# A graph-attention layer on one core: the numerator in two passes over halves of i, with early ranks and a one-hot sort

## The chip, the cores and the metric

The kernel runs on 1 core of one Trainium2 chip. The metric is the device time of one execution in microseconds (us). The engines are TensorE (PE; PEld is its weight load), VectorE (DVE), ScalarE (ACT), GpSimd (POOL) and SyncE (SP), and 16 DMA engines that all queues share. PSUM has 8 banks of 512 f32 columns.

## The reference

All tensors are f32, N = 2048 nodes, F = 128 features.

```python
h = maximum(layernorm(x), 0)                       # (N, F)
XW = h @ W
s_col, s_row = XW @ a[0, :F], XW @ a[0, F:]
den = exp(leaky_relu(s_row[:, None] + s_col[None, :], 0.01))     # (N, N), row k, column j
num = A @ den                                      # A is adj, (N, N)
att = where(num != 0, den / num, 0)                # row i, column j
out = x + A @ (att @ XW)
```

A full `A @ den` would be 2048 x 2048 x 2048. The kernel avoids it: `den[k, j]` is a maximum of two products, each of a factor of k by a factor of j, and which of the two wins depends only on whether s_row[k] + s_col[j] is positive. With the columns j sorted by s_col, each k changes side inside exactly one block of 128 sorted columns. In every other block its row of the sum is one of two running totals.

## The kernel before, in words

**Preparation.** `A` is loaded in 16 row tiles r of 128 x 2048 (1 MB each, L223, SP queue, a ring of 4 buffers), turned by PE (L335, 16 turns of 128 x 128 per tile) and copied by ACT from PSUM into `big` (L581), which then holds A-transposed: partition k, block t, column i. SP stores it to `adj_t_dram` (L232) in two halves of i, 8 pieces of 1 MB each, at most two pieces under way. Meanwhile PE makes XW and the two scores; DVE spreads s_col over all partitions (`c_diag` L705, PE L399, copies L710), takes the largest score (L712), and ranks every node by 16 compare instructions (L733, L738), whose counts over later tiles PE adds up (L420). POOL scatters a table (XW, scores, weight w) by rank to DRAM (L270) and loads it back sorted (L275).

**Slots.** From the ranks DVE works out for each node its block of columns and its place in one of 32 slots (L745 to L855). A slot is 126 rows of A-transposed, all of one block, plus 2 carry rows with the running totals. The carry rows are small matmuls over all of `big` (L449, folded by L469) and are stored behind the matrix (L617). DVE spreads the sorted w over partitions by `diag` (L861), PE (L475) and ACT (L620) into `w_bc`.

**Main loop.** For each slot s, POOL gathers its 128 rows of 2048 columns i from DRAM (1 MB, L283; slot 0 in two halves, L290) into a ring of 4. DVE makes its weights `den_now` (L872). PE runs four matmuls of 512 columns i (L504, L492), each into one PSUM bank, and DVE adds each to the numerator of its block J in `big` (L943, L882), which overwrites A-transposed there. Slots 0 to 15 only fill; slot 16 + J is the last one of block J. After it, per half of i, DVE multiplies numerator and att's numerator (scale, L890), ACT works out the inverse of the square in three steps (square, logarithm, exponential: L631, L634, L636), DVE multiplies both (att, L897) and PE adds att's product with sorted XW (L514), three slots behind. POOL copies that XW (L299). SP reloads the block of A-transposed behind it (L237). PE and DVE walk their lists in the order written, each step waiting on counters (semaphores); `num_done` counts PE's slot matmuls, `num_added` DVE's additions, `att_ok` the finished att halves.

**End.** PE turns the sums (L548), DVE multiplies (L972), and 64 matmuls of A with them follow (L566), each quarter with copy (L650), turn (L556), addition of x (L979) and store (L242).

## Time and profile before

| | |
|---|---|
| median of 3 runs | 361.23 us (359.96 to 362.61) |
| the profiled execution | 360.28 us |
| its span in the profile | 358.1 us |
| mean granted TensorE clock | 0.957 of full speed |
| first slot matmul | 116.48 us |
| first matmul of the last product (L566) | 297.3 us |
| bytes moved | 89.70 MB |

The page gives per engine the busy time and its share of the span. A timeline row is start, length, engine, line, operation, tiles, count and, in brackets, the idle time before it and what ended it. An f32 matmul shows as two records. A granted clock of 1.00 is 2.4 GHz, of 0.50 is 1.2 GHz.

### The profile page before, as it was taken

Reading aid. Unit: us, or ns where it says so; the run is one execution under the profiler, and the core shown is the slowest. Engines: PE = TensorE matmul, PEld = TensorE weight load, DVE = VectorE, ACT = ScalarE, POOL = GpSimd, SP = SyncE. Lnnn points to the kernel's source line nnn. Section 1 sums busy time; section 2 is a strip of 40 time slices with the busy share of each in tenths; the row PEclk is TensorE's granted clock in tenths of the full one; section 3 lists DMA queues with packets and bytes.
Section 4 is the critical chain, followed back from the end, with each engine's and each line's share of the span. In section 5 each row is a group of like instructions: output and inputs, shape, how many; then the busy total and the mean of one; then the engine's idle time right before and its main releaser. Section 6 shows DMA issues by size and latency. Waiting matters only on the chain.

```text
span 358.1 us, 4128 instructions
## 1 busy us (share of the span) xinstructions
PE 315.2 (88%) x1192; PEld 155.8 (44%) x1193; DVE 246.5 (69%) x427; ACT 153.1 (43%) x188; POOL 70.2 (20%) x82
## 2 busy tenths in 40 slices
PE   7999886297806999999949999999999989999995
PEld 2787775224202444444414444344444435444442
DVE  2971799889103788889999999999999973000001
ACT  1558796001304000000298888888899860000000
POOL 2000000377116223223220221342312000000000
PEclk9999998589967999999996999999999999999999
DMA  7988899999996889888861678767743477000002
GB/s 256 422 302 328 307 369 371 397 366 351 352 328 213 356 299 318 307 288 318 313 242 48 237 304 338 294 248 304 309 193 124 178 285 234 0 2 29 0 29 59
DMA packets 17875, 89.70 MB, mean 250 GB/s; under 512 B 1698, under 2 KB 3876, under 8 KB 9764
## 3 DMA queue, kind: packets, MB, share of 16 engines
q1 hardware_dynamic: 12276, 53.55, 40.5%
q0 software_dynamic: 5536, 35.70, 27.1%
q10 hardware_dynamic: 48, 0.26, 0.2%
q8 instruction: 8, 0.13, 0.1%
q14 instruction: 7, 0.06, 0.1%
HBM read 70.35 MB, written 19.16 MB: 250 GB/s over the span
## 4 chain that ended last, share of the span: by engine, by line
PE 41%; DVE 19%; issue 12%; POOL 5%; DVEq 4%; DMA 3%; ACT 3%; ACTq 0%; POOLq 0%
PE ps L492 19%; PE ps L566 15%; POOL table_dram L270 5%; DVE big L882 5%; DVE big L897 5%; DMA table<-table_dram 3%; PE ps L514 3%; DVE reg_w L733 3%; DVEq L876 3%; DVE reg_sq L733 3%; PE ps L475 2%; DVE den_now L738 1%; DVE reg_n L890 1%; PE ps L504 1%; ACT reg_sq L634 1%
## 5 line engine op out<-in xcount | busy, mean ns | idle before, releaser
L492 PE MATMUL ps<-ring,den_now 128*128 128x512 f32 x248 | 118.3, 604 | 6.5 <-DVE big L882 6.4
L882 DVE SCALAR_TENSOR_TENSOR big<-big,goes_on,ps 128x512 f32 (+1 forms) x98 | 82.0, 882 | 6.6 <-PE ps L492 5.6
L492 PEld LDWEIGHTS ps<-ring,den_now 128*128 128x128 f32 x248 | 46.5, 192 | 70.5 <-issue 47.5
L514 PE MATMUL ps<-big,xw_now 128*128 (+1 forms) x128 | 65.2, 604 | 1.4 <-DVE big L897 1.4
L631 ACT ACTIVATE reg_sq<-big 128x1024 f32 (+1 forms) x32 | 33.6, 1049 | 71.7 <-DVE big L882 70.2
L566 PE MATMUL ps<-big,ring 128*128 128x512 f32 x128 | 55.4, 592 | 0.0
L283 POOL DMA_INDIRECT ring<-adj_t_dram,slot_idx x31 | 31.2, 1006 | 103.8 <-PE ps L492 99.0
L897 DVE TENSOR_TENSOR big<-reg_n,reg_sq 128x1024 f32<-128x1024 f32 (+1 forms) x32 | 38.9, 1216 | 2.1 <-ACT reg_sq L636 2.0
L890 DVE SCALAR_TENSOR_TENSOR reg_n<-row_bc,w_inv,big 128x1024 f32<-128x1024 f32 x32 | 39.7, 1273 | 0.1
L979 DVE TENSOR_TENSOR ring<-ps,ring 128x512 f32<-128x512 f32 x4 | 2.8, 691 | 53.7 <-PE ps L556 53.7
L514 PEld LDWEIGHTS ps<-big,xw_now 128*128 128x128 f32 x128 | 24.7, 195 | 33.8 <-issue 31.6
L634 ACT ACTIVATE reg_sq<-reg_sq,eps_col 128x1024 f32<-128x1024 f32 x32 | 36.8, 1150 | 1.1
L581 ACT COPY big<-ps 128x512 f32<-128x512 f32 x64 | 32.5, 617 | 10.1 <-PE ps L335 10.1
L566 PEld LDWEIGHTS ps<-big,ring 128*128 128x128 f32 x128 | 24.1, 190 | 29.2 <-issue 28.9
L636 ACT ACTIVATE reg_sq<-reg_sq 128x1024 f32<-128x1024 f32 x32 | 33.8, 1057 | 1.1
L335 PE MATMUL ps<-ident,ring 128*128 128x128 f32 x256 | 30.8, 274 | 2.8 <-ACT big L581 1.8
L335 PEld LDWEIGHTS ps<-ident,ring 128*128 128x128 f32 x256 | 28.1, 141 | 5.4 <-issue 3.6
L650 ACT COPY ring<-ps 128x512 f32<-128x512 f32 x4 | 2.3, 586 | 59.2 <-PE ps L566 59.2
L270 POOL DMA_INDIRECT table_dram<-table,rank_u x16 | 17.8, 1110 | 26.1 <-DVE rank_u L748 21.5
L299 POOL TENSOR_SCALAR xw_now<-table 128x128 f32<-128x128 f32 x16 | 15.7, 984 | 16.8 <-PE ps L514 16.4
L872 DVE TENSOR_SCALAR den_now<-reg_w,slot_gp,slot_p 128x128 f32 x32 | 11.0, 342 | 7.2 <-issue 7.2
L475 PE MATMUL ps<-reg_sq,ones 128*128 128x512 f32 x8 | 5.4, 837 | 11.7 <-DVE reg_sq L861 11.7
(166 smaller groups left out, 204.9 us busy)
## 6 DMA issues: line engine op xcount, KB each, us to landing
ring<-in_adj SPq DMA_DIRECT2D x16, 1024.0 KB, 7.4
adj_t_dram<-big SPq DMA_DIRECT2D x16, 1024.0 KB, 6.7
big<-adj_t_dram SPq DMA_DIRECT2D x16, 1024.0 KB, 5.1
table<-table_dram POOLq DMA_DIRECT2D x1, 1048.0 KB, 12.0
out<-ring SPq DMA_DIRECT2D x4, 256.0 KB, 2.3
ring<-adj_t_dram,slot_idx POOLq DMA_INDIRECT x31, 6.7
table_dram<-table,rank_u POOLq DMA_INDIRECT x16, 5.7
adj_t_dram<-ring ACTq DMA_DIRECT2D x1, 256.0 KB, 7.6
```

The lines of the kernel that those rows point to most:

```text
L270: nc.gpsimd.indirect_dma_start(out=table_dram, out_offset=bass.IndirectOffsetOnAxis(ap=rank_u[:, t:t + 1], axis=0), in_=table[:, t, :], in ...
L335: last = nc.tensor.transpose(ps[:, C + g, k * P:(k + 1) * P], ring[:, r % RING, t * P:(t + 1) * P], ident[:])
L492: nc.tensor.matmul(ps[:, c, :], den_now[:, k, :], ring[:, k, c * CH:(c + 1) * CH], start=True, stop=True).then_inc(num_done, 1)
L514: nc.tensor.matmul(ps[:, C + c, :], xw_now[:, s, :], big[:, J, c * CH:(c + 1) * CH], start=False, stop=False, skip_group_check=True).then_ ...
L566: last = nc.tensor.matmul(ps[:, C + c, :], att_sum[:, t, :], big[:, t, c * CH:(c + 1) * CH], start=(t == 0), stop=(t == T - 1))
L581: nc.scalar.copy(big[:, g * G:(g + 1) * G, r * P:(r + 1) * P], ps[:, C + g, :].rearrange("p (k i) -> p k i", k=G)).then_inc(adj_sb, 1)
L631: nc.scalar.activation(half, big[:, J, h * H:(h + 1) * H], ACT.Square).then_inc(squared, 1)
L634: nc.scalar.activation(half, half, ACT.Ln, bias=eps_col[:, 1:2]).then_inc(logged, 1)
L636: nc.scalar.activation(half, half, ACT.Exp, scale=-1.0).then_inc(recip_ok, 1)
L882: V.scalar_tensor_tensor(out=part, in0=part, scalar=goes_on[:, bass.ds(s, 1)], in1=ps[:, c:c + n, :].rearrange("p b n -> p (b n)"), op0=AL ...
L890: V.scalar_tensor_tensor(out=scaled[:, half], in0=row_bc[:, half], scalar=w_inv[:, bass.ds(J, 1)], in1=big[:, J, half], op0=ALU.max, op1=A ...
L897: V.tensor_tensor(big[:, J, h * H:(h + 1) * H], scaled[:, h * H:(h + 1) * H], square[:, h * H:(h + 1) * H], ALU.mult).then_inc(att_ok, 1)
```

## The change

The order of the work is rewritten by hand on all engines.

- **Two passes.** A-transposed lies in two DRAM tensors, one for each half of i (1024 columns). A step g is one slot of one half: steps 0 to 31 are all slots of the first half, 32 to 63 those of the second. Each gather brings 128 rows of 1024 columns (0.5 MB) into a ring of 8. A step is two matmuls and one addition of 1024 columns. Block halves e = 0 to 15 (first half of i) are scaled at steps 16, 18, ... 46, one in two steps; e = 16 to 31 at steps 48 to 63, one a step. att follows two steps, the product three steps behind.
- **Stores.** The 8 stores of the first half are issued without a wait between them as soon as its columns are in `big`; the 8 of the second half behind them when all are. The loop waits for the first half alone; step 32 waits for the second.
- **Early ranks.** The spread of s_col needs no diagonal and stands ahead of the turns of tile 3 and of the row scores; the largest score is a POOL reduction over all partitions, spread by a matmul that PE waits for ahead of tile 7. Turns and counts stand in another order, and the ranks' follow-up stands ahead of the turns of tiles 14 and 15.
- **Sort.** The scatter and reload of the table are gone. POOL multiplies XW by w (2048 columns in one instruction) and stores it; from the ranks it makes 16 one-hot tiles `lo_hot`; 16 matmuls on PE sort w and the node numbers; XW is gathered by node number inside the loop. w is spread by 16 matmuls of 128 columns. Carries are matmuls of 256 columns in four quadrants, without a fold.
- **den on ACT.** The weights become relu(w * gp - p) on ACT, 6 steps ahead, once per step (64 in all; before 32 on DVE); the missing p is in the carries.
- **End.** The first half's sums are turned inside the loop. Three of the last products stand between the first quarters of the last matmuls.

```diff
+    def last_slot(e):
+        return e // T * S + T + e % T
+    def scale_step(e):
+        return 2 * e + T if e < T else S + e
+    def att_step(e):
+        return scale_step(e) + 2
+    def product_step(e):
+        return scale_step(e) + LAG
...
+            def store_piece(h, k):
+                t = k * PIECE_T
+                sp.dma_start(adj_t_rows[h][:, t:t + PIECE_T, :],
+                             big[:, t:t + PIECE_T, h * H:(h + 1) * H]).then_inc(adj_t_stored[h], 16)
+            sp.wait_ge(adj_sb, T // 2 * C)
             for k in range(PIECES):
-                half, t = k // (PIECES // 2), k % (PIECES // 2) * PIECE_T
-                if t == 0:
-                    sp.wait_ge(adj_sb, (half + 1) * T * C // 2)
-                if k >= 2:
-                    sp.wait_ge(adj_t_stored[k % 2], 16 * (k // 2))
-                sp.dma_start(adj_t_rows[:, t:t + PIECE_T, half * H:(half + 1) * H],
-                             big[:, t:t + PIECE_T, half * H:(half + 1) * H]).then_inc(adj_t_stored[k % 2], 16)
+                store_piece(0, k)
+            sp.wait_ge(adj_sb, T * C)
+            for k in range(PIECES):
+                store_piece(1, k)
...
+            for t in range(T - 1):
+                sp.wait_ge(att_used, (t + 1) * HC)
+                reload(0, t)
...
+            pool.wait_ge(nat_ok, 2)
+            nc.gpsimd.tensor_reduce(top[0:1, 0:1], s_nat[:], mybir.AxisListType.XYZWC, ALU.max).then_inc(max_ok, 1)
...
+            nc.gpsimd.tensor_tensor(table[:, :, 0:FO], table[:, :, 0:FO],
+                                    w_nat[:].unsqueeze(2).broadcast_to((P, T, FO)), ALU.mult).then_inc(xw_scaled, 1)
+            pool.wait_ge(xw_scaled, 1)
+            pool.dma_start(xw_dram.rearrange("(t p) f -> p t f", p=P), table[:, :, 0:FO]).then_inc(xw_stored, 16)
+            pool.wait_ge(lo_ok, 1)
             for t in range(T):
+                nc.gpsimd.tensor_scalar(lo_hot[:, t, :], iota_row, lo[:, t:t + 1], None,
+                                        ALU.is_equal).then_inc(lo_hot_ok, 1)
...
+            def gather(g):
+                h, s, k = g // S, g % S, g % HALF_RING
+                if g >= HALF_RING:
+                    pool.wait_ge(num_done, (g - HALF_RING + 1) * HC)
+                if g == HALF_RING - 1:
+                    pool.wait_ge(carry_stored[1], 64)
+                if g == S:
+                    pool.wait_ge(adj_t_stored[1], 16 * PIECES)
                 nc.gpsimd.indirect_dma_start(
-                    out=ring[:, s % RING, :], out_offset=None, in_=adj_t_dram,
-                    in_offset=bass.IndirectOffsetOnAxis(ap=slot_idx[:, s:s + 1], axis=0)).then_inc(
-                        gathered[s % RING], 16)
...
+            carries(0, 0, range(T))
+            pe.wait_ge(lo_hot_ok, T)
+            pe.wait_ge(sort_in_ok, 2)
+            for t in range(T):
+                last = nc.tensor.matmul(ps[:, 1, 0:2 * T], lo_hot[:, t, :], sort_in[:, t, :],
+                                        start=(t == 0), stop=(t == T - 1))
+            last.then_inc(sorted_done, 1)
             pe.wait_ge(adj_sb, T * C)
-            pe.wait_ge(weights_ok, 3)
...
+                for k in range(G):
+                    last = nc.tensor.matmul(ps[:, W_BANK[c], k * P:(k + 1) * P],
+                                            w_sorted[:, c * G + k:c * G + k + 1].broadcast_to((P, P)), ident[:],
+                                            start=True, stop=True, skip_group_check=True)
+                last.then_inc(w_bc_done, 1)
...
+            carries(1, 6, range(6, T))
...
+                pe.wait_ge(den_ok, g + 1)
+                pe.wait_ge(gathered[k], 16 * (g // HALF_RING + 1))
+                if g >= 2:
+                    pe.wait_ge(num_added, g - 1)
+                for c in range(HC):
+                    nc.tensor.matmul(ps[:, b + c, :], den_now[:, k, :], half_slots[k][:, c * CH:(c + 1) * CH],
+                                     start=True, stop=True).then_inc(num_done, 1)
+            def product(e):
+                h, J = e // T, e % T
+                if h == 0:
+                    pe.wait_ge(xw_gathered[J], 16)
+                if e == T:
+                    pe.wait_ge(carry_sb_ok, 2)
+                pe.wait_ge(att_ok, e + 1)
+                for c in range(HC):
+                    nc.tensor.matmul(ps[:, C + h * HC + c, :], table[:, J, 0:FO],
+                                     big[:, J, h * H + c * CH:h * H + (c + 1) * CH],
+                                     start=(J == 0), stop=(J == T - 1), skip_group_check=True).then_inc(att_used, 1)
...
+            e = 0
+            for g in range(STEPS):
+                slots(g)
+                while e < BLOCKS and product_step(e) <= g:
+                    product(e)
+                    e += 1
+                if g == product_step(T - 1) + 4:
+                    turn_sums(0)
...
+            store_carries(1, 6)
...
+            def den(g):
+                s, k = g % S, g % HALF_RING
+                if g >= HALF_RING:
+                    act.wait_ge(num_done, (g - HALF_RING + 1) * HC)
+                J = nc.scalar.value_load(block_int[0:1, s:s + 1], min_val=0, max_val=T - 1)
+                nc.scalar.activation(den_now[:, k, :], w_bc[:, bass.ds(J * P, P)], ACT.Relu,
+                                     bias=slot_np[:, s:s + 1], scale=slot_gp[:, s:s + 1]).then_inc(den_ok, 1)
...
+                V.scalar_tensor_tensor(out=part, in0=part, scalar=goes_on[:, s:s + 1],
+                                       in1=ps[:, b:b + HC, :].rearrange("p b n -> p (b n)"),
+                                       op0=ALU.mult, op1=ALU.add).then_inc(num_added, 1)
...
+            dve.wait_ge(exps_ok, 4)
+            dve.wait_ge(adj_t_stored[0], 16 * PIECES)
+            scales, atts = 0, 0
+            for g in range(STEPS):
+                if g == S:
+                    dve.wait_ge(adj_t_stored[1], 16 * PIECES)
+                add(g)
+                while atts < BLOCKS and att_step(atts) <= g:
+                    att(atts)
+                    atts += 1
+                while scales < BLOCKS and scale_step(scales) <= g:
+                    scale(scales)
+                    scales += 1
+                if g == product_step(T - 1) + 5:
+                    scale_sums(0)
+            while atts < BLOCKS:
```

PE between the carries and the first slots, before (L461 picks rows for the slots, L475 spreads w, L504 and L492 are slots):

```order
L449 MATMUL ps<-big,reg_n 32x512 x48
L461 MATMUL ps<-reg_sq,reg_w 128x96 x16
L449 MATMUL ps<-big,reg_n 32x512 x16
L469 MATMUL ps<-ring,fold 32x512 x4
L475 MATMUL ps<-reg_sq,ones 128x512 x4
L480 MATMUL ps<-den_now 128x512 x4
L504 MATMUL ps<-ring,den_now 128x512 x4
```

And now (L470 is the sort, L478 the pick, L487 the spread of w, L505 slots, L516 products):

```order
L456 MATMUL ps<-big,reg_n 32x256 x64
L470 MATMUL ps<-reg_sq,reg_w 128x32 x16
L456 MATMUL ps<-big,reg_n 32x256 x24
L478 MATMUL ps<-reg_sq,reg_w 128x96 x16
L487 MATMUL ps<-ident,w_sorted 128x128 x16
L456 MATMUL ps<-big,reg_n 32x256 x40
L505 MATMUL ps<-ring,den_now 128x512 x40
L516 MATMUL ps<-big,table 128x512 x2
L505 MATMUL ps<-ring,den_now 128x512 x4
```

The sort stands between the two carry groups, and 40 carry matmuls stand behind the spread of w. Two products stand behind every four slot matmuls.

DVE in one late slot before (L882 additions, L897 att, L890 scale):

```order
L882 SCALAR_TENSOR_TENSOR big<-big,goes_on,ps 128x1024
L895 ISA
L897 TENSOR_TENSOR big<-reg_n,reg_sq 128x1024
L880 REGISTER_ALU
L882 ISA
L882 SCALAR_TENSOR_TENSOR big<-big,goes_on,ps 128x1024
L895 REGISTER_ALU
L897 TENSOR_TENSOR big<-reg_n,reg_sq 128x1024
```

DVE in steps 17 and 18 now, and the block number's load of step 19 (L890 addition, L907 att, L899 scale):

```order
L890 SCALAR_TENSOR_TENSOR big<-big,goes_on,ps 128x1024
L884 TENSOR_LOAD block_int
L884 ISA x2
L890 ISA
L890 SCALAR_TENSOR_TENSOR big<-big,goes_on,ps 128x1024
L907 TENSOR_TENSOR big<-reg_n,reg_sq 128x1024
L899 SCALAR_TENSOR_TENSOR reg_n<-row_bc,w_inv,big 128x1024
L884 TENSOR_LOAD block_int
```

att and scale stand together behind the addition of the even step; the odd step has its addition alone.

## Rows read from the trace of the kernel before

**Rows 1.** the page's first part: busy us, share of the span, instructions

```profile
PE 315.2 (88%) x1192; PEld 155.8 (44%) x1193; DVE 246.5 (69%) x427; ACT 153.1 (43%) x188; POOL 70.2 (20%) x82
```

**Rows 2.** stretches: A:B length, busy us of each engine, PEclk, DMA share, GB/s

```profile
0.00:44.80 44.80, 40.57 (x263) 30.17 (x263) 25.82 (x87) 25.06 (x47) 1.97 (x15) 1.00 0.88 323
...
44.80:107.40 62.60, 38.45 (x374) 22.75 (x374) 43.48 (x126) 19.41 (x37) 20.28 (x19) 0.85 0.96 362
...
104.00:108.00 4.00, 0.00 (x0) 0.00 (x0) 0.42 (x2) 0.00 (x0) 1.01 (x1) 0.50 0.85 325
...
120.00:176.00 56.00, 55.84 (x131) 24.44 (x130) 48.97 (x82) 0.00 (x0) 15.34 (x17) 1.00 0.87 309
```

**Rows 3.** timeline of DVE: start us, us, line, operation, count, idle before

```profile
19.84 3.44 DVE L700 COPY table<-ps 128x390 f32<-128x390 f32 x6 [1.09 <-PE ps L380]
...
34.03 0.69 DVE L710 COPY reg_n<-ps 128x512 f32<-128x512 f32 x1 [8.21 <-PE ps L399]
...
41.79 2.35 DVE L733 TENSOR_SCALAR_CACHE_REDUCE reg_w<-reg_n,c_nat 128x2048 bf16<-128x2048 f32 x1
...
67.27 0.17 DVE L748 CAST rank_u<-rank 128x16 uint32<-128x16 f32 x1
...
81.16 2.29 DVE L827 TENSOR_TENSOR reg_w<-reg_n,xw_now 128x2048 f32<-128x2048 f32 x1
...
90.97 0.18 DVE L855 TENSOR_SCALAR goes_on<-goes_on 128x32 f32<-128x32 f32 x1
```

**Rows 4.** timeline of POOL

```profile
114.16 2.37 POOL L299 TENSOR_SCALAR xw_now<-table 128x128 f32<-128x128 f32 x4
...
276.45 1.37 POOL L299 TENSOR_SCALAR xw_now<-table 128x128 f32<-128x128 f32 x1 [5.68 <-PE ps L514]
```

**Rows 5.** timeline of PE; a record is one of two passes of an f32 matmul

```profile
50.80 1.95 PE L335 MATMUL ps<-ident,ring 128*128 128x128 f32 x16
...
86.04 3.81 PE L461 MATMUL ps<-reg_sq,reg_w 128*128 128x96 f32 x32 [2.05 <-DVE reg_sq L830]
...
108.53 5.42 PE L475 MATMUL ps<-reg_sq,ones 128*128 128x512 f32 x8 [11.69 <-DVE reg_sq L861]
...
116.48 3.67 PE L504 MATMUL ps<-ring,den_now 128*128 128x512 f32 x8 [1.67 <-issue]
```

**Rows 6.** groups of instructions, the whole span: busy us, mean ns, idle before

```profile
L492 PE MATMUL ps<-ring,den_now 128*128 128x512 f32 x248 | 118.3, 604 | 6.5 <-DVE big L882 6.4
...
L449 PE MATMUL ps<-big,reg_n 128*32 128x512 f32 x128 | 15.1, 626 | 0.0
```

**Rows 7.** the same view, shapes apart, DVE

```profile
L882 DVE SCALAR_TENSOR_TENSOR big<-big,goes_on,ps 128x1024 f32 x26 | 33.0, 1268 | 0.0
```

**Rows 8.** timeline of DVE in the late loop

```profile
182.23 1.21 DVE L897 TENSOR_TENSOR big<-reg_n,reg_sq 128x1024 f32<-128x1024 f32 x1
...
183.48 1.28 DVE L890 SCALAR_TENSOR_TENSOR reg_n<-row_bc,w_inv,big 128x1024 f32<-128x1024 f32 x1
...
184.68 1.22 DVE L897 TENSOR_TENSOR big<-reg_n,reg_sq 128x1024 f32<-128x1024 f32 x1
```

**Rows 9.** timeline of ACT

```profile
45.32 0.29 ACT L604 ACTIVATE gp_nat<-s_nat,shift 128x16 f32<-128x16 f32 x1
...
97.48 0.35 ACTq L617 DMA_DIRECT2D adj_t_dram<-ring  x1
...
353.31 0.58 ACT L650 COPY ring<-ps 128x512 f32<-128x512 f32 x1 [13.59 <-PE ps L566]
```

**Rows 10.** the page's groups, ACT's three steps of the inverse

```profile
L631 ACT ACTIVATE reg_sq<-big 128x1024 f32 (+1 forms) x32 | 33.6, 1049 | 71.7 <-DVE big L882 70.2
...
L634 ACT ACTIVATE reg_sq<-reg_sq,eps_col 128x1024 f32<-128x1024 f32 x32 | 36.8, 1150 | 1.1
...
L636 ACT ACTIVATE reg_sq<-reg_sq 128x1024 f32<-128x1024 f32 x32 | 33.8, 1057 | 1.1
```

**Rows 11.** view of the DMA issues: KB each, median us to landing

```profile
ring<-adj_t_dram,half_idx POOLq DMA_INDIRECT x2, 4.8
```

664 lines of the change are left out of this document (283 added, 381 removed).

## The prediction

> **What bounds the kernel now.** I read the page's first part, then the stretches, then the timelines of each engine. PE is busy for 315.2 us [rows 1]. The reader should see three stages.
>
> *To 116.5 us* the start of the slots is late. The DMA engines are busy for 0.88 and then 0.96 of the time [rows 2], but what ends last is a chain: the rank loop starts at 41.79, ranks are ready at 67.27, slot tables at 91.15 [rows 3], and then the sorted table has to come back; PE waits 11.69 us before the spread of w and starts slots at 116.48 [rows 5].
>
> *From 120 to 176* PE is busy for 55.84 of 56 us with slots while DMA moves 309 GB/s at a share of 0.87 [rows 2]: PE bounds, the gathers nearly do. 131 records in 56 us are 0.43 us each, so a matmul of 512 columns takes 0.86, a half step of two 1.72. (The mean of 604 ns [rows 6] overlaps the next one.)
>
> *After it* 64 slot and 64 product matmuls share PE with a DVE that has 3.65 us of work per block half: 1.19 for the addition (1.27 [rows 7], less the 0.08 by which neighbours overlap), 1.25 and 1.20 between starts for att and scale [rows 8]. Then 64 matmuls alone end the program.
>
> From the first slot matmul on, PE owes (64 slot steps + 32 products + 32 final pairs) x 1.72 = 220 us, before and after alike. Before, that stage took 358.1 - 116.5 = 241.6, so 22 us were waits and tail.
>
> **The change, part 1: when do slots start?**
>
> - *Rank loop.* Copies of the scores end at 19.84 + 3.44 = 23.3; the first column copy came only at 34.03 after an idle 8.21 [rows 3]. Now 16 matmuls of 128 columns (1.95 for 16 such records [rows 5], overlapping) run right behind them, four copies of 0.69 [rows 3] follow, no diagonal and no maximum. Start about 26.8, 15 us earlier.
> - *Its end* does not move by 15: its last compares wait for counts behind the turns of tile 13. These ended at 52.8 before (50.80 + 1.95 [rows 5]). The row scores on PE and two blocks of exponentials on ACT now stand ahead of them; I charge 1.6, then the last counts and three small sums: ranks at 57.0 instead of 67.3. PE's wait for POOL's maximum is hidden if POOL needs less than 8.6 us (POOL starts at 26.9; PE gets there at 35.5, behind column scores from 22.8 with 2.1, four tiles of turns at 1.8 and row scores with 3.4). No row shows this form; bounds are 0.6 (a POOL instruction on 128 columns [rows 4]) and an unknown top, and each us beyond 8.6 delays the start by up to one. I take it as hidden.
> - *Follow-up on DVE.* 67.27 to 81.16 was 13.9 [rows 3]. Nine small instructions for digits and sort inputs, and the step matrix moved ahead, add 3. DVE would be at the wait for the sort at 73.9.
> - *The sort.* POOL gets its digits at about 60. Sixteen one-hots cost 9.5 us at 0.59 each, or 22 at 1.37, the same operation beside a full DVE [rows 4]: done between 69.5 and 82. DVE falls idle at 73.9 and leaves POOL undisturbed, so I take 77.5. POOL's product over 2048 columns (16 x 0.59 = 9.5, from 43.5 on) is done before. PE idles behind its carries from about 72.5, and after an idle stretch the granted clock was 0.50, from 104 to 108 us [rows 2], so 16 small matmuls take 2: sorted at 79.5.
> - *To the slots.* Two chains leave there. DVE: 91.15 - 81.16 = 10.0 [rows 3], less the moved 0.7, plus two copies: tables at 89.2, the first gather lands 4.8 to 5.5 later [rows 11], at 94 to 95. PE: pick inputs 4.5, pick (L461) 3.8 [rows 5], spread of w 1.9, the last 40 of 128 carry matmuls 15.1 x 40/128 = 4.7 [rows 6]: 94.4. Behind them ACT copies and issues four stores at 0.35 [rows 9] before its first den: 1.9 + 0.5. **First slot at 97**, against 116.5. The first half's store is no limit: x, A, XW and that half are 27.4 MB, 12.9 more than the 14.5 MB moved by 44.8; at 362 GB/s [rows 2] they are through at 80.4.
>
> **Part 2: do the gathers keep up?** By the time gather 15 lands, DMA must have moved x, A, both halves of A-transposed, XW, carries and 16 gathers: 1.1 + 16.8 + 16.8 + 1.1 + 0.3 + 8.4 = 44.5 MB. 14.5 MB are moved by 44.8 (323 GB/s); the other 30 MB at 362 GB/s take 83 us: 127.5. PE wants that slot at 97 + 15 x 1.72 = 122.8. So the second half's 8.4 MB of stores, which run without brakes, cost **4.7 us**. Lower end 0 (stores give way; they are needed only at step 32), upper end 19 (309 GB/s [rows 2] is all the mix gives: 97 us, 141.7). I take the rate seen in the stretch that mixes loads and stores. Later steps need less than 309 GB/s.
>
> **Part 3: the loop.**
>
> - Steps 16 to 47. att(e) stands behind the addition of its own even step, and that addition needs both matmuls of the step. PE goes on with the odd step, 1.72, then needs att(e): 0.08 + 1.19 + 1.21 + 0.07 = 2.55 after the even step's end. It waits 0.83, and does so for 16 products: **13.3 us**. Before, products stood three whole slots behind, so att was done by then.
> - Steps 48 to 63. DVE needs 3.65 per step, PE 3.44: 16 x 0.21 = **3.4**. ACT needs 1.05 + 1.15 + 1.06 = 3.26 [rows 10] + den. Den is not in the trace; between 0.29 for 16 columns with a pointer bias [rows 9] and 0.58 for 512 I take 0.4. 3.7 is 0.05 above DVE for ten steps, 0.5, which is inside the rounding. In steps 16 to 47 ACT has 6 us for 4.1.
> - den leaves DVE: 0.26 between starts saved. Taken back it would add 10 x 0.26 = 2.6 to the last steps, so ACT is the better place by these rows. The Trainium skill (ScalarE: Activation LUTs, Rules for kernel authors) says to use VectorE, not ScalarE, for relu; by that page's formula with two pointer operands I estimate 0.48 per den, and 3.74 a step, 0.9 us on the sum. No run here shows it yet.
> - End. Last addition before the first final matmul 0.8; turns of both sums 1.8; the scaling of the second sums, which PE now waits for, 1.9; three turns of products 1.3; tail from the last copy 358.1 - 353.3 = 4.8 [rows 9].
>
> Sum: 220 + 13.3 + 3.4 + 0.8 + 1.8 + 1.9 + 1.3 + 4.8 = 247.3, against 241.6 before: the loop itself gets slower. Span 97 + 4.7 + 247.3 = 349.0. The profiled execution lies 2.2 us above its span: 351.2; the median lies another 0.95 above it, which is within the spread of runs. I say **351**.
>
> **Rivals.**
>
> - *A, faster: 333 (331 to 343).* Stores give way, and PE's odd steps hide att because additions start earlier than I think: 351 - 4.7 - 13.3. For: slots had a share of 0.87, so DMA has room. Against: order and waits fix the product's delay. Chance 0.17.
> - *B, late start: 361 (357 to 366).* POOL's maximum, or one-hots at 1.37 each, hold PE or DVE: sorted at 84 or turns 5 us late give 5 to 10 us. For: no row shows a POOL reduction. The Trainium skill (GPSIMD Engine Reference, Cross-partition) times a reduction along partitions of 2048 columns at 247.7 us; for 16 columns I estimate 1.9 plus the start of the instruction, so by that page it is hidden. Chance 0.17.
> - *C, the other side: 365 (361 to 370), slower.* The DMA engines are the bound up to gather 15, because unbraked stores and gathers of 4 KB rows mix badly: at 309 GB/s the lag is 19 instead of 4.7. It turns the result round below about 318 GB/s. For: gathers never exceeded 309 in their stage. Against: there PE paced them, with a share of 0.87. Chance 0.14.
> - *D, the change does not do what it says:* slots start with the second half's stores, so near 116: 370. The waits exclude it but for a fault; 0.01, inside C.
>
> My forecast, 344 to 357, has 0.52.
>
> **Chances.** A measurement of this kernel tells about 1%, 3.6 us, from no change. Faster (below 357.6): 0.51 + 0.17 + 0.05 of B + 0.01 of C = 0.74. Within 1%: 0.01 + 0.10 of B + 0.05 of C = 0.16. Slower: 0.02 of B + 0.08 of C = 0.10. The range leaves out 0.1 on each side, the lower part of A and the upper part of B and C: 336 to 362.
>
> **What would show it.** Rank loop starting near 27 and ending near 57; POOL's maximum below 8.6 us; one-hots at 0.6 to 1.4 us each; sorted w near 79.5; first slot near 97. In the first 16 steps PE idle for some 5 us in all, ended by gathers. From step 16 an idle of about 0.8 us ahead of every product, ended by att. DVE full from step 48 at 3.65 per step. The prediction is wrong if PE waits much for gathers after step 20, if the granted clock falls to 0.50 inside the loop, or if POOL holds the turns.

## The result, and the profile after

The changed kernel takes 364.37 us (median of 9 runs, 362.68 to 364.94), the one before 361.12 in the same session (9 runs). The ratio is 1.0091, with a 95% interval of 1.0067 to 1.0114: just under 1% slower. The forecast was 351 us, 336 to 362, faster. The profiled execution took 364.02 us, its span is 362.5, against 360.28 and 358.1 before.

PE's busy time hardly moved, from 315.2 [rows 1] to this (the page's first part):

```profile
PE 317.0 (87%) x1391; PEld 165.0 (46%) x1391; DVE 230.8 (64%) x344; ACT 179.9 (50%) x251; POOL 107.9 (30%) x116
```

So PE waits about as long as before (45.5 us of its span, 42.9 before), in other places. I take the stages in order. **Up to the slots**, the timeline of DVE (rank loop, ranks, the wait for the sort, tables), then of POOL (maximum, one-hots, gather 7), then of PE (the sort, last carries, first slot, first product):

```profile
27.35 2.35 DVE L748 TENSOR_SCALAR_CACHE_REDUCE reg_w<-reg_n,c_nat 128x2048 bf16<-128x2048 f32 x1
...
58.51 0.17 DVE L762 TENSOR_TENSOR rank<-rank,ps 128x16 f32<-128x16 f32 x1
...
78.47 2.29 DVE L851 TENSOR_TENSOR reg_w<-reg_n,den_now 128x2048 f32<-128x2048 f32 x1 [2.60 <-PE ps L470]
...
87.40 0.18 DVE L878 TENSOR_SCALAR goes_on<-goes_on 128x32 f32<-128x32 f32 x1
```

```profile
27.30 0.34 POOL L291 CROSS_LANE_REDUCE top<-s_nat 128x1 f32<-128x16 f32 x1 [24.39 <-DVE s_nat L732]
...
61.65 10.83 POOL L303 TENSOR_SCALAR reg_w<-den_now,lo 128x128 f32<-128x128 f32 x16 [11.79 <-DVE lo L780]
...
106.47 0.94 POOL L321 DMA_INDIRECT ring<-adj_t,slot_idx  x1 [9.30 <-DMA adj_t<-ring]
```

```profile
74.61 3.76 PE L470 MATMUL ps<-reg_sq,reg_w 128*128 128x32 f32 x32
...
89.97 4.52 PE L456 MATMUL ps<-big,reg_n 128*32 128x256 f32 x80
103.18 2.04 PE L505 MATMUL ps<-ring,den_now 128*128 128x512 f32 x2 [8.69 <-ACT den_now L634]
...
142.19 1.96 PE L516 MATMUL ps<-big,table 128*128 128x512 f32 x4 [0.60 <-DVE big L907]
```

The long chain is 14 us shorter: rank loop from 27.35 (41.79 in [rows 3]), ranks at 58.7, tables at 87.6 (87.40 + 0.18), last carry matmul done at 94.5. But the first slot starts at 103.18, because of this (ACT's timeline; ACTq is an issue of a DMA):

```profile
94.96 5.50 ACTq L618 DMA_DIRECT2D adj_t<-ring  x4
102.43 0.49 ACT L634 ACTIVATE den_now<-reg_w,slot_np,slot_gp 128x128 f32 x1 [7.50 <-issue]
```

Four issues took 5.50, where one took 0.35 [rows 9], and the first den came 2 us behind them. The stretches (length, busy us of PE, PEld, DVE, ACT and POOL, PEclk, DMA share, GB/s) show what was going on:

```profile
44.80:103.20 58.40, 42.19 (x510) 34.46 (x510) 37.48 (x110) 19.30 (x36) 22.32 (x25) 0.91 1.02 408
103.20:107.00 3.80, 3.80 (x5) 1.64 (x6) 0.09 (x1) 1.98 (x5) 0.53 (x1) 0.57 1.03 409
107.00:134.00 27.00, 27.00 (x61) 10.19 (x60) 19.24 (x16) 8.86 (x18) 20.29 (x23) 1.00 0.86 313
...
142.00:245.50 103.50, 86.22 (x193) 35.27 (x193) 78.23 (x67) 67.89 (x84) 48.97 (x41) 1.00 0.75 253
245.50:293.70 48.20, 46.66 (x108) 18.91 (x108) 46.95 (x40) 44.78 (x48) 6.67 (x5) 1.00 0.63 224
```

The DMA engines are full (1.02) to the first slot, at 408 GB/s, above the 362 of [rows 2]. The first slots then run at a granted clock of 0.57, near the lower level, after PE had been idle for 8.69 us; from 107 it is 1.00. The seven gathers issued before that (view of the DMA issues from 86 to 100 us; last, the median us to landing) needed three times the 4.8 of [rows 11]:

```profile
ring<-adj_t,slot_idx POOLq DMA_INDIRECT x7, 14.1
```

**Steps 0 to 15**: no wait for gathers shows. Additions come 1.80 apart, not 1.72 (DVE's timeline):

```profile
108.69 1.28 DVE L890 SCALAR_TENSOR_TENSOR big<-big,goes_on,ps 128x1024 f32 x1 [0.50 <-PE ps L505]
110.51 1.28 DVE L890 SCALAR_TENSOR_TENSOR big<-big,goes_on,ps 128x1024 f32 x1 [0.54 <-PE ps L505]
```

**Steps 16 to 47**, PE's timeline and DVE's beside it:

```profile
193.81 1.96 PE L516 MATMUL ps<-big,table 128*128 128x512 f32 x4 [1.07 <-DVE big L907]
195.60 3.60 PE L505 MATMUL ps<-ring,den_now 128*128 128x512 f32 x8
200.27 1.96 PE L516 MATMUL ps<-big,table 128*128 128x512 f32 x4 [1.07 <-DVE big L907]
```

```profile
197.70 1.28 DVE L890 SCALAR_TENSOR_TENSOR big<-big,goes_on,ps 128x1024 f32 x1 [1.66 <-PE ps L505]
198.90 1.22 DVE L907 TENSOR_TENSOR big<-reg_n,reg_sq 128x1024 f32<-128x1024 f32 x1
```

Two steps take 200.27 - 193.81 = 6.46; three pairs of matmuls without a wait take 5.15 (measured in e2 below). From the first product at 142.19 to the one at 245.50 there are 16 such periods: 103.3 us, 20.9 more than 16 x 5.15. **Steps from 48**: DVE is busy for 46.95 of 48.20 us (last stretch above), and soon takes 3.72 a step (266.36 to 270.08):

```profile
266.36 1.27 DVE L890 SCALAR_TENSOR_TENSOR big<-big,goes_on,ps 128x1024 f32 x1
...
270.08 1.27 DVE L890 SCALAR_TENSOR_TENSOR big<-big,goes_on,ps 128x1024 f32 x1
```

The spans differ by 13.5 us from the forecast 349.0:

| | forecast | measured | difference |
|---|---|---|---|
| first slot | 97.0 | 103.2 | +6.2 |
| lag of gathers | 4.7 | 0 | -4.7 |
| first slot to first product, 20 steps | 34.4 | 39.0 | +4.6 |
| 16 periods of two steps | 95.7 | 103.3 | +7.6 |
| from 245.5 to the end | 117.2 | 117.0 | -0.2 |

### The profile page after: what moved, and what is told of

It is laid out like the page before. It is cut to its first block, busy times and chain, and to the rows that moved or that the text cites. A ratio compares the mean times of both kernels' runs of the same rounds, so it can differ in the third digit from the quotient of the medians.

```text
span 362.5 us, 4404 instructions
## 1 busy us (share of the span) xinstructions
PE 317.0 (87%) x1391; PEld 165.0 (46%) x1391; DVE 230.8 (64%) x344; ACT 179.9 (50%) x251; POOL 107.9 (30%) x116
## 4 chain that ended last, share of the span: by engine, by line
PE 67%; DVE 19%; issue 5%; DVEq 3%; ACTq 2%; DMA 2%; ACT 0%; SPq 0%
PE ps L505 21%; PE ps L516 16%; PE ps L536 15%; DVE big L907 6%; PE ps L347 4%; PE ps L456 3%; DVEq L884 2%; DVE big L890 2%; DVE reg_w L748 2%; DVE den_now L753 2%; DMA reg_w<-in_x 2%; ACTq L618 1%; DVE reg_sq L748 1%; DVE reg_w L710 1%; PE ps L478 1%
## 5 line engine op out<-in xcount | busy, mean ns | idle before, releaser
L505 PE MATMUL ps<-ring,den_now 128*128 128x512 f32 x256 | 118.0, 605 | 9.2 <-ACT den_now L634 8.7
L890 DVE SCALAR_TENSOR_TENSOR big<-big,goes_on,ps 128x1024 f32 x64 | 81.8, 1278 | 52.7 <-PE ps L505 52.6
L321 POOL DMA_INDIRECT ring<-adj_t,slot_idx x64 | 68.2, 1066 | 95.7 <-PE ps L505 63.6
L505 PEld LDWEIGHTS ps<-ring,den_now 128*128 128x128 f32 x256 | 47.7, 193 | 74.0 <-issue 63.6
L516 PE MATMUL ps<-big,table 128*128 128x512 f32 x128 | 62.5, 611 | 18.6 <-DVE big L907 18.5
L536 PE MATMUL ps<-big,row_bc 128*128 128x512 f32 x128 | 56.3, 594 | 2.0 <-DVE row_bc L914 1.3
L644 ACT ACTIVATE reg_sq<-big 128x1024 f32<-128x1024 f32 x32 | 33.7, 1053 | 32.7 <-DVE big L907 21.9
L516 PEld LDWEIGHTS ps<-big,table 128*128 128x128 f32 x128 | 22.1, 189 | 58.1 <-issue 48.7
L634 ACT ACTIVATE den_now<-reg_w,slot_np,slot_gp 128x128 f32 x64 | 30.9, 487 | 35.5 <-PE ps L505 25.2
L899 DVE SCALAR_TENSOR_TENSOR reg_n<-row_bc,w_inv,big 128x1024 f32<-128x1024 f32 x32 | 41.0, 1282 | 1.5
L907 DVE TENSOR_TENSOR big<-reg_n,reg_sq 128x1024 f32<-128x1024 f32 x32 | 39.0, 1219 | 1.0 <-ACT reg_sq L648 1.0
L536 PEld LDWEIGHTS ps<-big,row_bc 128*128 128x128 f32 x128 | 24.1, 190 | 31.6 <-issue 30.1
L307 POOL DMA_INDIRECT table<-xw_dram,node_sorted x16 | 21.1, 1321 | 4.9 <-issue 4.9
```

The source lines that it names most:

```text
L321: nc.gpsimd.indirect_dma_start(out=half_slots[k], out_offset=None, in_=adj_t[h], in_offset=bass.IndirectOffsetOnAxis(ap=slot_idx[:, s:s + ...
L505: nc.tensor.matmul(ps[:, b + c, :], den_now[:, k, :], half_slots[k][:, c * CH:(c + 1) * CH], start=True, stop=True).then_inc(num_done, 1)
L516: nc.tensor.matmul(ps[:, C + h * HC + c, :], table[:, J, 0:FO], big[:, J, h * H + c * CH:h * H + (c + 1) * CH], start=(J == 0), stop=(J == ...
L536: last = nc.tensor.matmul(ps[:, c, :], att_sum[:, t, :], big[:, t, c * CH:(c + 1) * CH], start=(t == 0), stop=(t == T - 1))
L644: nc.scalar.activation(sq, big[:, J, h * H:(h + 1) * H], ACT.Square).then_inc(squared, 1)
L890: V.scalar_tensor_tensor(out=part, in0=part, scalar=goes_on[:, s:s + 1], in1=ps[:, b:b + HC, :].rearrange("p b n -> p (b n)"), op0=ALU.mul ...
```

## The experiments

All totals are medians; the changed kernel stands at 364.4, the one before at 360.8 to 361.7 in every session. A ratio is to the kernel before, with its 95% interval.

**The late first slot.** e1 moves the den tiles ahead of the second half's carries:

```diff
-            store_carries(1, 6)            # behind the copies of w
             for g in range(DEN_LEAD):
                 den(g)
+            store_carries(1, 6)
```

> The changed kernel with one piece moved: ScalarE makes the first six den tiles ahead of copying and storing the second half's carries, not behind it. Theory 1 (late start is ScalarE's four issues, 5.50 us, with 0.37 of copy and about 2.3 of first den): the first slot matmul starts right behind the last carry matmul, at 94.6 to 95.5 instead of 103.18. The ring slot of gather 7 still waits for the carries' landing near 106, so slot 7 (wanted at 95 + 7 x 1.8 = 107.6) waits for a gather that lands near 111: 3 to 4 us come back, and the total falls by 4 to 5 us, to about 359.5. Rival (DMA share 1.03 is the limit, the issues only show it): first slot near 95, but gathers 0 to 6 land late as well, and the whole gain goes: total 363 to 365, with PE idle ended by gathers in the first 16 steps.

362.66 us, ratio 1.0041 [1.0019, 1.0063]: 1.7 less. PE's timeline, then POOL's:

```profile
99.16 25.93 PE L505 MATMUL ps<-ring,den_now 128*128 128x512 f32 x52 [4.04 <-DMA ring<-adj_t,slot_idx]
```

```profile
108.59 0.94 POOL L321 DMA_INDIRECT ring<-adj_t,slot_idx  x1 [10.78 <-DMA adj_t<-ring]
```

Neither theory as written. The start moved by 4.0, to the landing of gather 0, 4 us behind the last carries: ScalarE's queue had hidden a second limit. Gather 7 left 2.1 us later than in the changed kernel (106.47).

e3 stores each half's carries by one DMA of 128 rows:

```diff
-                for q in range(4):
-                    act.dma_start(adj_t[h][N:N + 2 * T, q * Q:(q + 1) * Q],
-                                  carry_sb[h][q * 2 * T:(q + 1) * 2 * T, :])
+                act.dma_start(adj_t[h][N:N + 2 * T, :].rearrange("k (q i) -> q k i", q=4), carry_sb[h])
```

> The changed kernel with the carries of each half stored by one DMA of 128 rows of 1 KB where four of 32 rows stood; the order of ScalarE is unchanged. Theory 1 (only the first of four issues is quick, 0.31 us, as the single one before was at 0.35; each next one waits 1.5 to 1.9 us for the engine's queue): the issue takes 0.3 to 0.5 us, the first slot starts 4 to 5 us earlier, near 98.5, and gather 7 goes out 2 to 4 us earlier too: total about 360. Rival (the issue's price goes by its rows or bytes, whatever their number): the one issue takes about 5 us and the total stays within 0.5 us.

364.08 us, the same. ACT's timeline, PE's and POOL's:

```profile
95.77 0.52 ACTq L617 DMA_DIRECT2D adj_t<-ring  x1
...
101.52 0.49 ACT L633 ACTIVATE den_now<-reg_w,slot_np,slot_gp 128x128 f32 x1 [0.97 <-issue]
```

```profile
99.62 7.74 PE L505 MATMUL ps<-ring,den_now 128*128 128x512 f32 x12 [4.32 <-DMA ring<-adj_t,slot_idx]
```

```profile
111.36 0.93 POOL L321 DMA_INDIRECT ring<-adj_t,slot_idx  x1 [13.39 <-DMA adj_t<-ring]
```

The issue costs 0.52, as Theory 1 had it, but the total obeys the rival: gather 0 sets the start again, and gather 7, which waits for the carries, left 4.9 us later (111.36, not 106.47). From the first issue that is 15.6 us against 11.5. The one DMA also walks its rows in another order of dimensions, and whether that or the single issue made it late was not separated.

e4 holds the second half's stores until the first slot step is done (`sp.wait_ge(num_done, HC)` ahead of them).

> The changed kernel with the stores of the second half of A-transposed held back until the first slot step's matmuls are done; all else as it is. Theory 1 (four issues in a row cost 5.5 us only because the second half's stores hold the DMA queues full): ScalarE's four issues at about 95 take under 2.5 us, the first slot starts at 98 to 100, gather 7 goes out before 101. In the first 16 steps stores then meet the gathers, and PE may wait for some: total 358 to 362. Rival (the price lies in issuing, not in the load on the DMA engines): the four issues still take over 4.5 us, the first slot stays at 102 to 103.5 and the total is the same or up to 3 us more, for stores that now come later.

ACT's timeline, then the stretch of these issues:

```profile
95.65 1.74 ACTq L619 DMA_DIRECT2D adj_t<-ring  x4
```

```profile
95.60:97.40 1.80, 0.00 (x0) 0.00 (x0) 0.00 (x0) 0.02 (x1) 1.40 (x2) 1.00 1.06 312
```

368.41 us, ratio 1.0192 [1.0144, 1.0239]. The four issues fell from 5.50 to 1.74 and the first slot to 99.09: the stores under way are what made issuing dear. A full DMA share alone is not it, for the share was 1.06 during these issues too, with gathers and carries but none of the second half's stores. But the 8.4 MB then came beside the slots, PE was busy for 24.8 of the 30 us from 110 to 140, and the total is worse than either theory said.

e9 adds to e1 that the second half's carries wait in a free piece of `reg_sq`, so that gather 7 waits for nothing.

> The changed kernel with the den tiles first and the second half's carries in another buffer (gather 7 waits for no carries); att and the gathers of XW rows as they are. Theory 1 (the wait of gather 7 took back what the earlier first slot gave in e1): first slot near 99, PE idle before 125 under 2.5 us in all, total 4 to 5 us below the changed kernel, 359.5 to 360.5, where the den tiles alone gave 1.7. Rival (the load on the DMA engines alone took it back, and e5 gained from the later XW gathers): total within 1 us of e1, 361.7 to 363.7.

360.73 us, ratio 0.9972 [0.9951, 0.9993], 1.9 below e1 and 3.6 below the changed kernel, so freeing gather 7 gains. How much of e1's gain its wait had taken is less sure: the two traces differ by only 0.7 us, in the first product (139.05, e1's at 139.71) and in the span (359.4 and 360.1), and e9 waits 0.76 for a gather at 106.62, e1 0.64 at 125.73.

**The wait ahead of each product.** e2:

```diff
     def att_step(e):
-        return scale_step(e) + 2
+        return scale_step(e) + (1 if e < T else 2)
```

> The changed kernel with att of block half e one step earlier, at its scale step + 1 instead of + 2, for the first 16 block halves (steps 16 to 47); the product stays where it is. Theory 1 (PE waits 1.07 us ahead of each product because att stands behind the addition of the same even step): the wait vanishes, the period of two steps falls from 6.46 to about 5.4 (three pairs of matmuls at 1.8), and the total by 16 x 1.07 = 17 us, to 347. Rival (something else in that stage is next: ScalarE's three functions and two dens, 4.3, VectorE's 4.9 in an order that waits for the reciprocal, or gathers): the period stays above 5.8 and the total falls by less than 11 us; PE's idle time is then ended by VectorE additions or by DMA.

344.8 us, ratio 0.9537 [0.9489, 0.9585]. PE's timeline has no gap between these products and a period of 158.03 - 152.88 = 5.15:

```profile
152.88 1.88 PE L516 MATMUL ps<-big,table 128*128 128x512 f32 x4
...
158.03 1.88 PE L516 MATMUL ps<-big,table 128*128 128x512 f32 x4
...
226.51 1.95 PE L516 MATMUL ps<-big,table 128*128 128x512 f32 x4 [1.37 <-DVE big L907]
```

It gave 19.6 us, more than the 17 of the bracketed idle time: what counts is the period, 1.31 us shorter. A bracket begins only at the end of the last record, and without a wait the next record would overlap that end. Of 1.31 x 16 = 20.9 the last period kept 1.8: the product at 226.51, the first of the second half, has a late att and waits 1.37.

e10 leaves att and puts every product one step later (`LAG = 4`).

> The changed kernel with every product one step later (scale step + 4 where + 3 stood); att stays at + 2, so VectorE's order is untouched. Theory 1 (PE loses 1.31 us at each of 16 products because it reaches the product before att is through, and nothing else in that stage binds): the period of two mid steps falls from 6.46 to 5.15 to 5.3, as it did with the earlier att, and the total falls by 17 to 20 us, to 344 to 347. Rival (the earlier att gained by giving ScalarE its squares back sooner, and att's place matters, not the product's): the period stays above 5.8, ended by the reciprocal or by additions, and the total falls by less than 10 us.

346.9 us, ratio 0.9588 [0.9545, 0.963], period 5.15 (products at 180.00 and 185.15). The distance between att and its product decides, not att's own place. Why it stays 2.1 above e2 was not tested; PE waits 3.72 before the final pairs here, 0.64 in e2.

e11 puts all 32 att one step earlier.

> The changed kernel with att one step earlier for all 32 block halves, those of steps 48 to 63 too (e2 did it for the first 16 alone). Theory 1 (in the last steps att must wait for ScalarE's three functions and a den, 3.74 from the addition's end, which is just later than the next addition's end): the period there rises from 3.72 to 3.85 to 4.0, and the total is 1 to 4 us above e2's 344.8. Rival (only the order on VectorE counts, 0.08 of waiting between att and scale goes): the period falls to 3.65 and the total is 0.5 to 1.5 us below e2's.

347.71 us, 2.9 above e2. The late period *fell* to 3.56 (the rival's direction), yet the total rose (Theory 1's). PE ran ahead and then stood before the final pairs, which need the last addition. DVE's timeline, then PE's:

```profile
235.82 1.23 DVE L907 TENSOR_TENSOR big<-reg_n,reg_sq 128x1024 f32<-128x1024 f32 x1 [0.95 <-ACT reg_sq L648]
```

```profile
276.29 8.74 PE L536 MATMUL ps<-big,row_bc 128*128 128x512 f32 x16 [3.36 <-issue]
```

In e2 this wait is 0.64 and the 16 records take 7.10, 1.6 less; here the granted clock was 0.81 over these records, behind the idle time. The last addition started at 274.92, in e2 at 273.40, for e11 has two intervals of 4.49 and 4.57 between additions that e2 has not. In each of them att waits for ScalarE's inverse (0.89 and 0.95, the latter shown above): that is Theory 1's wait, in two steps and not in all.

**The pace of steps 0 to 15, and den.** e5 joins e2, e9 and a later start of the XW gathers (gather 16 in place of 8).

> Three edits on the changed kernel: att one step earlier in steps 16 to 47; the first six den tiles ahead of the second half's carries, which now wait in another buffer, so that gather 7 waits for nothing; gathers of XW rows begin 8 steps later, at gather 16, since GpSimd's issues (three in 3.74 us) were slower than PE's two early steps (3.60). Theory 1 (gather 7 stood behind the carries' landing, and that took back half of what an earlier first slot gave): first slot at 99.2 as with the dens alone, released by the landing of gather 0, no further wait for gathers, total 344.8 - 4.0 = 341, perhaps 340.5. Rival (the DMA engines at a share above 0.97 up to 110 us have no more to give): the first slot is at 99, but PE idles 2 us or more for gathers before 125, and the total stays above 342.5.

341.22 us, ratio 0.9435 [0.9401, 0.9468]: Theory 1's total, though waits of 4.11 and 0.61 for gathers are there too. The gains of e2 (19.6) and e9 (3.6) alone make 341.2, so the later XW gathers show no gain of their own. e7 adds to e5 that additions are made bank by bank:

```diff
+                if g < SPLIT:              # SPLIT = T
+                    for c in range(HC):    # wait, add 512 columns, release bank c
```

> The three edits, and in steps 0 to 15 the addition is made bank by bank, two of 512 columns where one of 1024 stood, each released to PE by itself. Theory 1 (PE's 1.80 us a step, where 1.72 was owed, is a loop: slots of step g wait for the addition of g - 2, which starts behind the second matmul of g - 2 and takes 1.28; the first weights are then loaded too late): additions of two steps come 3.44 to 3.48 us apart where they stood 3.60, and the total falls by 1 to 1.5 us against the three edits alone. Rival (0.08 us a step is what two waits and a new den tile cost PE): the period stays at 3.60 and the total within 0.5 us.

```profile
110.16 1.51 DVE L894 SCALAR_TENSOR_TENSOR big<-big,goes_on,ps 128x512 f32 x2 [0.58 <-PE ps L504]
111.88 1.51 DVE L894 SCALAR_TENSOR_TENSOR big<-big,goes_on,ps 128x512 f32 x2 [0.21 <-DVE big L894]
```

340.25 us, 1.0 below e5, and 1.72 a step. So 1.80 was a loop: slots of g wait for the whole addition of g - 2.

e8 puts den back on DVE. It leaves out the change to the carries that this formula of den needs, so its output is wrong and only its time is read here.

> The changed kernel with den on VectorE, as before, where the change has it on ScalarE; its formula there is max(w gp, -p), so the values differ, the work does not. Theory 1 (VectorE bounds steps 48 to 63, and 0.26 to 0.34 us of den comes on top of 3.65 in ten of them, and on the addition ahead of each late att in steps 16 to 47): period of steps 48 to 57 at 3.9 to 4.05 where 3.72 stood, that of two mid steps at 6.7 to 6.9 where 6.46 stood, and the total rises by 4 to 9 us, less up to 2 for a first den that no longer stands behind ScalarE's issues. Rival (ScalarE's 3.26 + 0.48 = 3.74 a step is the bound there): the late period stays at or below 3.75, the total falls by 2 to 5 us, since the first slot comes earlier.

368.59 us, ratio 1.0199 [1.0161, 1.0237], 4.2 above the changed kernel, with a first slot 4.0 and a first product 2.3 *earlier* (99.14, 139.88). So den on DVE cost more than 4.2 in the loop: 6.0 from the first product to the end by the two traces. The period of two mid steps is 6.71 (6.46 in the changed kernel). DVE's late period is 260.47 - 256.50 = 3.97, where it was 3.72:

```profile
256.50 1.27 DVE L886 SCALAR_TENSOR_TENSOR big<-big,goes_on,ps 128x1024 f32 x1
257.69 0.34 DVE L875 TENSOR_SCALAR den_now<-reg_w,slot_gp,slot_np 128x128 f32 x1
...
260.47 1.27 DVE L886 SCALAR_TENSOR_TENSOR big<-big,goes_on,ps 128x1024 f32 x1
```

**The stores.** e6 is e5 with the second half's stores two at a time, as before.

> The three edits, and the second half's stores two at a time, each waiting for the landing of the one two ahead, as the kernel before did. Theory 1 (gather 0 takes 10.8 us to land, where it took 4.8 before, because 8.4 MB of unbraked stores stand in the same DMA engines): the engines' load at 88 to 99 is lower, gather 0 lands in under 7 us, the first slot follows the last carry matmul at 94.6 to 96, and the total falls by 2 to 4 us against the three edits alone. Rival (two pieces of 1 MB in flight fill the engines as well as eight do): gather 0 lands in 9 us or more, first slot at 98 or later, total within 1 us of the three edits alone.

340.95 us, the same as e5. PE's timeline:

```profile
94.75 1.96 PE L507 MATMUL ps<-ring,den_now 128*128 128x512 f32 x4 [0.70 <-DMA ring<-adj_t,slot_idx]
...
103.69 1.96 PE L507 MATMUL ps<-ring,den_now 128*128 128x512 f32 x4 [1.73 <-issue]
...
138.60 1.96 PE L518 MATMUL ps<-big,table 128*128 128x512 f32 x4 [0.22 <-DVE big L911]
```

The start is Theory 1's, the total the rival's. The first slot came 3.3 earlier, but PE then stood eight times up to 114.21, for 6.5 us in all (two waits ended by gathers, three by den tiles), and the first product came at 138.60, against 138.56 in e5. e12 adds the stores two at a time to e7.

> All edits that gained, together: att one step earlier in steps 16 to 47, the den tiles first, carries of the second half in another buffer, XW gathers 8 steps later, additions bank by bank in steps 0 to 15, and the second half's stores two at a time. Theory 1 (stores and gathers up to gather 15 fill the DMA engines until about 120 us, so that an earlier first slot is paid for in waits for gathers): total 339.5 to 340.5, no more than 0.7 us below e7's 340.25. Rival (with the shorter early steps the earlier first slot of 94.75 counts): total 338 or less.

340.18 us, no gain on e7's 340.25. e13 takes the stores out of the first 16 steps (`sp.wait_ge(num_added, T)` ahead of them).

> The three edits of e5 with the additions bank by bank (as e7), and all stores of the second half held back until the sixteenth addition is done; then they go out unbraked beside steps 16 to 31. Theory 1 (stores and gathers fill the DMA engines up to 120 us, and this alone keeps the first product at 137.7 to 138.6 whatever the first slot's start): without the stores gather 0 lands in 5 to 7 us, the first slot starts at 94.6 to 96, PE waits less than 1.5 us up to step 15, and the first product starts at 131 to 134. Behind it the stores meet gathers and reloads, which want 300 to 325 of some 415 GB/s: PE waits for gathers there and what was gained is paid back, total 338 to 344. Rival (the first 16 steps wait for something else: den tiles, GpSimd's issues, the clock at its lower level): the first product starts at 136 or later although the stores are away, and the total is above 341.

341.93 us, ratio 0.9464 [0.9417, 0.951]. PE's timeline and one stretch:

```profile
129.47 1.95 PE L516 MATMUL ps<-big,table 128*128 128x512 f32 x4
...
169.37 5.40 PE L505 MATMUL ps<-ring,den_now 128*128 128x512 f32 x8 [6.79 <-issue]
```

```profile
80.00:90.00 10.00, 10.00 (x108) 8.51 (x104) 6.60 (x22) 2.34 (x4) 1.84 (x2) 0.97 0.03 7
```

The first product came 8.3 us before e7's (137.73), and moving the stores was the only difference: 4.9 of it ahead of the first slot (93.66, e7's 98.57), 3.4 in the steps. All of it was paid back later, 6.79 in one wait at step 32, whose gather needs the last store. And from 80 to 90 us the DMA engines now moved 7 GB/s. So e14 spreads the stores, on top of e7:

```diff
             for k in range(PIECES):
+                if k >= 3:
+                    sp.wait_ge(num_added, 4 + 4 * (k - 3))
                 store_piece(1, k)
```

> As e13, but the second half's stores are spread: three of the eight pieces of 1 MB go out at once (the engines had 3 to 7 GB/s to move from 80 to 89 us in e13), the other five behind the additions 4, 8, 12, 16 and 20, so that the last is off before gather 32 asks for it at step 24. Theory 1 (the DMA engines have the room, 415 GB/s against 305 to 325 for gathers and reloads, and unbraked stores only take it at the wrong time): first slot at 94.6 to 96, first product at 129.5 to 131, PE's wait of 6.79 at step 32 gone, total 332 to 335. Rival (one piece each four steps, 6.9 us, is 150 GB/s on top of 305, more than the engines have, so that gathers land later than the 13.7 us of eight ring slots allow): PE waits for gathers from step 8 on, first product at 133 or later, total 336 to 340.

**333.17 us**, ratio 0.9223 [0.9194, 0.9253]: 28 us below the kernel before, the best here. PE's timeline, and the landing of the gathers issued from 86 to 100, then of those from 117 to 131:

```profile
94.18 22.58 PE L506 MATMUL ps<-ring,den_now 128*128 128x512 f32 x52
...
131.32 1.95 PE L517 MATMUL ps<-big,table 128*128 128x512 f32 x4 [0.23 <-DVE big L918]
```

```profile
ring<-adj_t,slot_idx POOLq DMA_INDIRECT x10, 6.5
```

```profile
ring<-adj_t,slot_idx POOLq DMA_INDIRECT x8, 14.0
```

PE goes from the carries into the slots without a gap; a few waits of 0.2 to 0.4 follow between 117 and 129. The first gathers meet few stores: three pieces had been sent by 73, and the fourth goes out at 102.2. From 94 to 131 the DMA engines are as full as before (a share of 1.00 to 1.02) and gathers are slow again, but they are issued up to eight steps ahead by then, and PE hardly waits. The first product is 1.9 behind e13's, so the stores still cost that much, and the wait of 6.79 at step 32 is gone. e15 sends four pieces at once.

> As e14, but four pieces at once and four behind the additions 4, 8, 12 and 16. Theory 1: the fourth piece is still under way when gather 0 goes out at 88, which then lands up to 2.5 us later; there is one piece less later on: first slot 95 to 97.5, first product at 130 to 132, total 333 to 336. Rival (load ahead of the first gathers costs more than load later): first slot at 98, as with eight pieces, and total 336 to 340.

333.66 us, ratio 0.9247 [0.9219, 0.9274], no different, with the first slot at 94.87 and the first product at 131.58; the gathers from 86 to 100 landed in 6.5 here too. Last, the spread stores on the changed kernel and nothing else:

> The changed kernel with the spread stores of e14 and nothing else: three pieces of the second half at once, five behind the additions 4, 8, 12, 16 and 20; ScalarE's order, carries, att and additions are those of the change. Theory 1 (the unbraked stores made the late start: four issues of carries took 1.74 us with stores held in e4, and gather 0 lands early): first slot at 98 to 99.5 where 103.18 stood, gather 7 out near 102, no wait for gathers up to step 15, first product at 137 to 138.5 where 142.19 stood, total 359 to 361. Rival (the four issues and the first den cost what they cost with part of the stores still under way): first slot at 101 or later, total above 362.

359.75 us, ratio 0.9971 [0.9946, 0.9997], 4.6 below the changed kernel. ACT's timeline and PE's:

```profile
95.05 1.83 ACTq L620 DMA_DIRECT2D adj_t<-ring  x4
```

```profile
98.57 32.27 PE L507 MATMUL ps<-ring,den_now 128*128 128x512 f32 x68 [4.00 <-ACT den_now L636]
```

First slot at 98.57, first product at 137.98, as Theory 1 had them. There was one wait for a gather, 0.68 at 131.53, where it forecast none.

## Why the prediction was wrong

Two steps failed above all: the start of the slots, where four issues were priced at 0.35 each and the first gathers at 4.8 to 5.5 us of landing, and the wait ahead of each product in steps 16 to 47, whose size was 13.3 where 20.9 was measured. With 4.6 us more in the 20 early steps, and 4.7 less for the lag of gathers, they make the 13.5 us by which the span was off.

**Right:** the chain up to the carries. Rank loop 26.8 (27.35), ranks 57.0 (58.7), one-hots at 0.59 to 1.37 (10.83 / 16 = 0.68), sorted w 79.5 (78.4), tables 89.2 (87.6), end of the carries 94.4 (94.5). For sorted w this was in part luck: the one-hots were done at 72.5, not 77.5, PE did not idle ahead of the sort but ran carries until 74.6, and the 16 sort matmuls took 3.76 at a granted clock of 1.00, not 2. The maximum on POOL was hidden, with 0.34 us. From the figure of the Trainium skill (GPSIMD Engine Reference, Cross-partition) for 2048 columns I had scaled an estimate of 1.9 for 16; the trace's 0.34 is far below it and decides, and by either it is hidden. Right too: that att would end a wait ahead of every product, DVE full from step 48, and the last part within 0.2 us.

**Wrong, the first slot (6.2 us).** The term was four stores issued at 0.35 each. I took one issue's price for each of four. In this trace they cost 5.50, and 1.74 to 1.83 once the second half's stores were held back or spread (e4, e16). The same stores made the gathers' landing 14.1 us in place of 4.8 to 5.5, for gather 0 about 10 (e1: issued at 89.23, first slot at 99.16); so even with ACT's issues out of the way the start was 99 (e1, e3, e8), not 94 to 95. I had priced the second half's stores in bytes, at one rate up to gather 15, and not in latency for whoever issues or waits meanwhile.

**Wrong, the lag (4.7).** It was 0 in a kernel whose start was 6 us late and whose mix moved 408 GB/s, not 362. With slots that start earlier the cost is there: stores took 8.3 us of the first product (e7 against e13), and with the start at 94.75 (e6) PE stood 6.5 us in the first steps. So that stores and gathers share one limit, as this term and rival C have it, was real, though not at C's 309 GB/s. When the stores go out matters more than their bytes: e14 moves the same bytes and loses 1.9 of those 8.3.

**Wrong, the product's wait (13.3).** It was 20.9, the largest miss (7.6). The mechanism was as written, as e2 and e10 show, the size was not. By rows: product to slots 1.79 (I had 1.72), slots to the even addition 197.70 - 195.60 = 2.10 (1.80), addition and att 2.42 (2.40), att to product 0.15 (0.07): 6.46 a period, where my terms make 5.99. I used the pitch of 0.43 per record everywhere and set its length of 604 ns [rows 6] aside, because it overlaps the next. But who waits for a result waits for the length of the last record, here 0.17 more than the pitch, and for a hand-over of 0.2, where I had 0.08. The same slip lies in the 1.80 per step: I took it that a step of slots never waits for the addition two steps back.

**Wrong, 20 early steps (4.6).** About 1.6 is the lower clock of the first slots (five records kept PE busy for 3.80, where five pitches are 2.15), 1.5 the 1.80 pace in 18 steps, 1.2 two waits of 0.56 and 0.60 ahead of the first product; the rest is the length of the last record before each wait. I had named the clock for the sort, and not asked what PE's idle time before the first slot would do.

**Small:** den on ACT takes 0.487, not 0.4. The formula of the Trainium skill (ScalarE: Activation LUTs, What ACT_TABLE_LOAD costs), 186 ns, 0.833 ns a column and 93 ns for each pointer operand, gave the estimate of 0.48, and that was the better one. The same page's rule to use VectorE for relu (Rules for kernel authors) would have cost 4.2 us here, for all that DVE takes 0.34 for what takes ACT 0.487 (e8): an engine that is faster at one operation is no better place when it is the bound. I forecast 0.26 per late step for taking den back; it was 3.97 - 3.72 = 0.25.

Of the rivals, A (stores give way, odd steps hide att) fell on both counts. B named a late start, but for POOL, which was innocent. C put the loss on the lag of gathers, which was 0. That the ranges of B and C hold the measured 364.4 is luck. None joined the misses that made the result: a late start for another reason and a larger wait.

## What to carry to other kernels

Count a dependent wait by when the last result is there (here the pitch, 0.17 us for the rest of the last record, and 0.15 to 0.2 for the hand-over), and multiply by how often the loop runs: one line that put att one step earlier was worth 19.6 us. Stores that nobody needs soon are better sent when the DMA engines have room, and not just ahead of transfers that something waits for: here the first gathers landed in 14.1 us beside them and in 6.5 without, and four issues took 5.50 and 1.74. Sent a piece every four steps, once a reserve of gathers was under way, the same bytes cost 1.9 us of the first product. And look behind the limit that the profile names: here ACT's issues, gather 0, gather 7's wait and the stores stood one behind the other, and each taken away alone changed the total by anything from 4.6 us less (e16) to 4.0 more (e4).

## What the hardware showed

- Issues of DMAs on ACT in a row: 0.31 for the first, 5.50 for four beside unbraked stores at a DMA share of 1.02; 3.05 beside stores two at a time, at 1.02 (e6); 1.74 with the stores held, at 1.06 (e4). The kernel before had one, at 0.35.
- Between two den tiles ACT stood 0.97 us in e3, beside the stores, and 0.16 in e13 without them. Each den is preceded by the load of a register from a tile; whether that is what slows was not tried.
- Gathers of 512 KB landed in a median of 14.1 us beside unbraked stores. In e14 it was 6.5 for those issued from 86 to 100 us, when three pieces had been sent by 73 and the fourth was yet to come, and 14.0 for those issued from 117 to 131, at a share of 1.02. The Trainium skill (DMA: Bandwidth & Descriptors, Queues, rings and completion order) says that each DMA engine takes turns between the queues that have work, packet by packet; the changed kernel's trace agrees in that the gathers went on beside older stores: the last store, issued at 86, took 26.0 us to land, the seven gathers behind it a median of 14.1.
- A store of 128 rows in one DMA was through 15.6 us after its issue, the same rows in four DMAs 11.5 us after the first issue (e3); the order of dimensions differed too.
- The DMA engines moved 408 GB/s over 58 us in the mix of loads, stores and gathers.
